# Other tiles made the mixed ones, accumulating weight copies for half of them, five output buffers instead of three, and an index bound on the second transfers

### Which function is being tuned?

```python
x = x + tanh(g_xattn) * xattn(ctx_512, layernorm(x), Wq, Wk, gamma)
x = x + tanh(g_ffn)   * ffn(layernorm(x), ...)

def ffn(x):                     # T = 2048 tokens, D = 512, I = 256, E = 8 experts, top 2
    shared = silu(x @ shared_gate_w) * (x @ shared_up_w) @ shared_down_w
    top_val, top_idx = top_k(x @ router_w, 2)
    probs = zeros.at[token, top_idx].set(sigmoid(top_val))
    xin = probs.T[:, :, None] * x
    gate, up = split(einsum('etd,edf->etf', xin, gate_up_w), 2)
    h = silu(gate) * up
    return shared + einsum('eti,eid->etd', h, down_w).sum(over experts)
```

### What does the change do?

- The mixed tiles are now 9, 12, 14, 17, 19, 22, 24, 27, 29 (9, 11, 13, 15, 18, 21, 24, 27, 30 before). The staging copies and second transfers move with them.
- Where a mixed tile lies three tiles behind the last (`far`), its four gate and up copies on VectorE are written as a multiplication by 1 with an accumulated sum that nothing reads, and they are issued two and two with a gate between, instead of four in a row.
- From job 26 (tile 10) on, y has five buffers in turn: two of `y_sb`, one of `tmp`, two of `x2`.
- The second transfers have a bound of T - 1 on the index, with out-of-range rows left out and no error; no mixed scatter waits for the earlier second transfers any more.

```diff
-    MIXED = (9, 11, 13, 15, 18, 21, 24, 27, 30)
+    MIXED = (9, 12, 14, 17, 19, 22, 24, 27, 29)
...
-    Y_FROM = 26
+    Y_FROM, Y_TURN = 26, (0, 2, 3, 4, 1)
...
+    def far(m):
+        return m > 0 and MIXED[m] - MIXED[m - 1] > 2
...
-        return j % 2 if j < Y_FROM else (j - Y_FROM) % 3
+        return j % 2 if j < Y_FROM else Y_TURN[(j - Y_FROM) % len(Y_TURN)]
...
-            return y_sb[:, y_slot(j)] if y_slot(j) < 2 else tmp[:, 0, :]
+            return (y_sb[:, 0], y_sb[:, 1], tmp[:, 0, :], x2[:, 2, :], x2[:, 3, :])[y_slot(j)]
...
                 if m is not None:
-                    if m:
-                        pool.wait_ge(doubles_out, 16 * m)
                     pool.wait_ge(scatter_ready, 1)
...
                 G.indirect_dma_start(out=out[:, :], out_offset=bass.IndirectOffsetOnAxis(ap=idx_d[:, m:m + 1], axis=0),
-                                     in_=y_at(job_of("M", t)), in_offset=None, compute_op=ALU.add
+                                     in_=y_at(job_of("M", t)), in_offset=None, compute_op=ALU.add,
+                                     bounds_check=T - 1, oob_is_err=False
                                      ).then_inc(doubles_out, 16)
...
             scatter(29)
             scatter(30)
+            scatter_doubles(29)
             scatter(31)
-            scatter_doubles(30)
             scatter(32)
             scatter(33)
...
-                if y_slot(j) == 2 and k is None:
+                if y_slot(j) >= 2 and k is None:
                     act.wait_ge(scatter_ready, 1)
...
-                V.tensor_copy(unit_gu[:, g], w_gu[:, bass.ds(e * (DC * F2), DC * F2)]).then_inc(gu_staged, 1)
+                w = w_gu[:, bass.ds(e * (DC * F2), DC * F2)]
+                if far(m):
+                    V.tensor_scalar(unit_gu[:, g], w, 1.0, None, ALU.mult, ALU.add,
+                                    accum_out=stage_sum[:, g:g + 1]).then_inc(gu_staged, 1)
+                else:
+                    V.tensor_copy(unit_gu[:, g], w).then_inc(gu_staged, 1)
...
             stage_up(3, 0)
             stage_up(3, 1)
+            weight_of(16)
+            gate(31)
             stage_up(3, 2)
             stage_up(3, 3)
-            weight_of(15)
-            gate(30)
-            weight_of(16)
-            gate(31)
```

More of the change, by code:

```diff
@@ L87, in flamingo_gated_block @@
     NJ = len(JOBS)
-    Y_FROM = 26
-    assert Y_FROM % 2 == 0
+    Y_FROM, Y_TURN = 26, (0, 2, 3, 4, 1)
     def mixed_at(j):
@@ L222, in flamingo_gated_block @@
         p_t = sb("p_t", [P, XG])
+        stage_sum = sb("stage_sum", [P, 4])
         p_junk = sb("p_junk", [P, XG, E])
@@ L663, in _ @@
             scatter(12)
-            scatter_doubles(11)
             gather(17)
             scatter(13)
+            scatter_doubles(12)
             gather(18)
             scatter(14)
-            scatter_doubles(13)
             gather(19)
             scatter(15)
+            scatter_doubles(14)
             gather(20)
             scatter(16)
-            scatter_doubles(15)
             gather(21)
@@ L678, in _ @@
             scatter(18)
+            scatter_doubles(17)
             gather(23)
             scatter(19)
-            scatter_doubles(18)
             gather(24)
             scatter(20)
+            scatter_doubles(19)
             gather(25)
@@ L687, in _ @@
             scatter(22)
-            scatter_doubles(21)
             gather(27)
             scatter(23)
+            scatter_doubles(22)
             gather(28)
@@ L1044, in _ @@
             turned_h(28)
-            stage_down(2, 0)
-            stage_down(2, 1)
             silu_of(29)
@@ L1050, in _ @@
             turned_h(29)
-            stage_down(2, 2)
-            stage_down(2, 3)
+            stage_down(2, 0)
+            stage_down(2, 1)
             silu_of(30)
@@ L1056, in _ @@
             turned_h(30)
-            stage_down(3, 0)
-            stage_down(3, 1)
+            stage_down(2, 2)
+            stage_down(2, 3)
             silu_of(31)
@@ L1062, in _ @@
             turned_h(31)
-            stage_down(3, 2)
-            stage_down(3, 3)
+            stage_down(3, 0)
+            stage_down(3, 1)
             silu_of(32)
@@ L1068, in _ @@
             turned_h(32)
-            stage_down(4, 0)
-            stage_down(4, 1)
+            stage_down(3, 2)
+            stage_down(3, 3)
             silu_of(33)
@@ L1074, in _ @@
             turned_h(33)
-            stage_down(4, 2)
-            stage_down(4, 3)
             silu_of(34)
@@ L1080, in _ @@
             turned_h(34)
+            stage_down(4, 0)
+            stage_down(4, 1)
             silu_of(35)
@@ L1084, in _ @@
             turned_h(35)
-            stage_down(5, 0)
-            stage_down(5, 1)
+            stage_down(4, 2)
+            stage_down(4, 3)
             silu_of(36)
@@ L1090, in _ @@
             turned_h(36)
-            stage_down(5, 2)
-            stage_down(5, 3)
+            stage_down(5, 0)
+            stage_down(5, 1)
             silu_of(37)
@@ L1096, in _ @@
             turned_h(37)
+            stage_down(5, 2)
+            stage_down(5, 3)
             silu_of(38)
@@ L1100, in _ @@
             turned_h(38)
-            stage_down(6, 0)
-            stage_down(6, 1)
             silu_of(39)
@@ L1106, in _ @@
             turned_h(39)
-            stage_down(6, 2)
-            stage_down(6, 3)
+            stage_down(6, 0)
+            stage_down(6, 1)
             silu_of(40)
@@ L1112, in _ @@
             turned_h(40)
+            stage_down(6, 2)
+            stage_down(6, 3)
             silu_of(41)
@@ L2300, in _ @@
             stage_up(1, 1)
+            weight_of(11)
+            gate(26)
             stage_up(1, 2)
             stage_up(1, 3)
-            weight_of(11)
-            gate(26)
             weight_of(12)
             gate(27)
+            weight_of(13)
+            gate(28)
             stage_up(2, 0)
@@ L2310, in _ @@
             stage_up(2, 3)
-            weight_of(13)
-            gate(28)
             weight_of(14)
             gate(29)
+            weight_of(15)
+            gate(30)
             stage_up(3, 0)
             stage_up(3, 1)
+            weight_of(16)
+            gate(31)
             stage_up(3, 2)
             stage_up(3, 3)
-            weight_of(15)
-            gate(30)
-            weight_of(16)
-            gate(31)
+            weight_of(17)
+            gate(32)
+            weight_of(18)
+            gate(33)
             stage_up(4, 0)
@@ L2326, in _ @@
             stage_up(4, 3)
[L2327 to L2330, removed]
             weight_of(19)
             gate(34)
+            weight_of(20)
+            gate(35)
             stage_up(5, 0)
             stage_up(5, 1)
+            weight_of(21)
+            gate(36)
             stage_up(5, 2)
             stage_up(5, 3)
[L2337 to L2340, removed]
             weight_of(22)
             gate(37)
+            weight_of(23)
+            gate(38)
             stage_up(6, 0)
@@ L2346, in _ @@
             stage_up(6, 3)
-            weight_of(23)
-            gate(38)
             weight_of(24)
@@ L2354, in _ @@
             stage_up(7, 1)
+            weight_of(26)
+            gate(41)
             stage_up(7, 2)
             stage_up(7, 3)
-            weight_of(26)
-            gate(41)
             weight_of(27)
```

### What did one profiled run look like?

One profiled execution on the slowest core, in us unless ns is written; L12 is line 12 of the kernel. 1 busy time (PEld: TensorE's weight loads), 2 busy tenths in 40 slices (PEclk: granted clock), 3 DMA queues, 4 the chain that ended last, 5 costly groups with the idle time before them and its releaser, 6 DMA issues.

```text
span 400.0 us, 6568 instructions
## 1 busy us (share of the span) xinstructions
PE 363.2 (91%) x2024; PEld 202.2 (51%) x2026; DVE 230.3 (58%) x820; ACT 210.9 (53%) x412; POOL 148.0 (37%) x123
## 2 busy tenths in 40 slices
PE   8957789989999999999999999699999999989930
PEld 4413478557845688558776433234444444434610
DVE  1799999899998689852737455245325151502100
ACT  2595878485762696353222473556645546363310
POOL 2200121120624331222305447367475665555241
PEclk9987999999999999999999999899999999999975
DMA  7999970284767542358333654646573846567444
GB/s 220 383 387 382 391 249 2 26 223 149 212 94 196 165 71 36 52 141 179 39 43 72 93 104 69 113 84 86 100 116 71 132 73 114 84 109 118 63 52 52
DMA packets 30649, 53.48 MB, mean 134 GB/s; under 512 B 4758, under 2 KB 8086, under 8 KB 30614
## 3 DMA queue, kind: packets, MB, share of 16 engines
q0 software_dynamic: 11216, 24.52, 38.7%
q1 hardware_dynamic: 19110, 28.40, 20.3%
q10 hardware_dynamic: 288, 0.13, 0.1%
HBM read 28.60 MB, written 24.45 MB: 133 GB/s over the span
## 4 chain that ended last, share of the span: by engine, by line
PE 34%; DMA 26%; issue 15%; DVE 11%; ACT 5%; POOL 4%; POOLq 1%; SPq 1%; ACTq 0%; DVEq 0%
DMA out_dram<-y_sb,idx 11%; PE gate_up L1329 11%; PE down L1375 8%; DMA out_dram<-y_sb,tmp 7%; DMA out_dram<-tmp 6%; PE gate_up L1340 6%; DMA xs<-in_x_dram 2%; PE gate_up L1336 2%; DVE ge_words L1762 2%; ACT junk L732 1%; PE front L1205 1%; PE turned_x L1309 1%; POOL xg L566 1%; ACT x L769 1%; DVE top L1803 1%
## 5 line engine op out<-in xcount | busy, mean ns | idle before, releaser
L1340 PE MATMUL gate_up<-w_gu,xT 128*128 x192 | 87.0, 597 | 0.0
L1329 PE MATMUL gate_up<-xT,w_shgu 128*128 128x128 f32 x544 | 63.8, 276 | 1.1 <-ACT xT L780 1.1
L1329 PEld LDWEIGHTS gate_up<-xT,w_shgu 128*128 128x128 f32 x544 | 62.2, 192 | 3.6 <-issue 2.3
L592 POOL DMA_INDIRECT out_dram<-y_sb,idx x22 | 41.6, 1893 | 55.7 <-ACT y_sb L836 19.9
L2097 DVE SCALAR_TENSOR_TENSOR h<-gate_up,p_t,silu 128x256 f32<-128x256 f32 x33 | 15.9, 482 | 72.7 <-ACT silu L803 63.7
L566 POOL DMA_INDIRECT xg<-x_rows,idx x34 | 39.2, 1153 | 43.7 <-DMA x_rows<-payl 13.5
L1340 PEld LDWEIGHTS gate_up<-w_gu,xT 128*128 128x128 f32 x192 | 35.2, 192 | 36.3 <-issue 36.3
L1375 PE MATMUL down<-w_dn,hT 128*128 x100 | 47.7, 603 | 3.2 <-ACT hT L812 3.2
L836 ACT ACTIVATE y_sb<-down,gates 128x512 f32<-128x512 f32 x42 | 28.8, 688 | 38.8 <-PE down L1375 23.2
L2068 DVE COPY sim<-w_gu 128x2048 f32 x36 | 42.1, 1228 | 1.6 <-issue 1.0
L732 ACT ACTIVATE junk<-sim,probe 128x512 int8<-128x512 f32 x44 | 31.2, 713 | 14.8 <-DVE probe L1753 7.9
(11 more groups left out here) (237 smaller groups left out, 527.8 us busy)
## 6 DMA issues: line engine op xcount, KB each, us to landing
w_gu<-in_L_ffn_gate_up_w_dram SPq DMA_DIRECT2D x8, 1024.0 KB, 11.5
xs<-in_x_dram SPq DMA_DIRECT2D x4, 1024.0 KB, 7.6
w_dn<-in_L_ffn_down_w_dram SPq DMA_DIRECT2D x8, 512.0 KB, 11.3
out_dram<-xs SPq DMA_DIRECT2D x4, 1024.0 KB, 6.8
x_rows<-x SPq DMA_DIRECT2D x4, 1024.0 KB, 5.2
out_dram<-y_sb POOLq DMA_DIRECT2D x16, 256.0 KB, 4.6
w_gu<-in_ctx_dram SPq DMA_DIRECT2D x4, 256.0 KB, 5.8
xg<-x_rows,idx POOLq DMA_INDIRECT x34, 4.3
```

What stands on the lines that cost most here:

```text
L592: G.indirect_dma_start(out=out[0:2 * N, :] if t < EARLY else out[:, :], out_offset=bass.IndirectOffsetOnAxis(ap=rows, axis=0), in_=y_at(j) ...
L1329: mm = TE.matmul(g_b[j % 2][:, f * P:(f + 1) * P], w_shgu[:, c, f * P:(f + 1) * P], xT[:, x_slot(j), c], start=(c == 0), stop=(c == DC - 1))
L1340: mm = TE.matmul(g_b[j % 2][:, :], xT[:, x_slot(j), c], w_gu[:, bass.ds(experts[n] * (DC * F2) + c * F2, F2)], start=(c == 0), stop=(c == ...
```

### How long did it take before?

| what | value |
|---|---|
| time, median of 3 runs | 399.69 us (398.49 to 400.45) |
| the profiled execution's own time | 401.78 us |
| its span | 400.0 us |
| TensorE matmul busy | 363.2 us (91%) |
| VectorE, ScalarE, GpSimd busy | 230.3, 210.9, 148.0 us |
| TensorE busy in 260 to 280, 280 to 300, 320 to 340, 360 to 380 us | 20.00, 19.86, 20.00, 20.00 us |
| TensorE busy in 240 to 260 us, its granted clock there | 16.76 us, 0.91 |
| gate and up matmuls of two whole-expert tiles in a row begin at | 363.20 and 369.29 us |
| one VectorE TENSOR_SCALAR of 128x512 f32 (line 2088) | 0.49 us |

### What did the forecast say?

TensorE, gapless from 260 us at about 6.1 us a tile, sets the pace; without stalls it ends at 378.3 instead of 383.1 us. Last scatter near 380.2 plus 9.45 gives 389.7; predicted 390.0 us, range 386.5 to 395.5.

### Did it help?

The edit saved 2.9% of the run time.

| | before | after |
|---|---|---|
| median | 399.09 us (397.75 to 400.45, 4 runs) | 387.26 us (386.88 to 388.03, 4 runs) |
| ratio, with 95% interval | | 0.9709 (0.9673 to 0.9746) |
| profiled execution, its span | 401.78, 400.0 us | 387.37, 385.6 us |
| VectorE busy, GpSimd busy | 230.3, 148.0 us | 246.6, 141.6 us |
| all transfers | 53.48 MB, 30649 packets, 4758 of them under 512 B | 51.15 MB, 30649 packets, 5900 of them under 512 B |

The kernel is 11.8 us faster. The two profiled spans differ by 14.4 us, since the profiled execution of before (401.78 us) was slower than any of the four timed ones; what follows about places in time is read from the spans.

What follows compares the result with a forecast made beforehand.

Steps and rivals of the forecast that it cites:

- the sum: Whole kernel: TensorE ends at 378.3 us, last scatter goes out near 380.2, 9.45 us more gives 389.7.
- a tail that follows from them: After TensorE's last matmul: last scatter issued about 1.9 us behind it, near 380.2 us, instead of 7.4 us.
- the stall near 254 us: ScalarE held tile 11's y 7.82 us for tile 9's second transfer, TensorE idle 3.15 us; five buffers save 3.9 us.
- two idle pieces: TensorE near 355 us: two idle pieces, together 1.0 us, claimed to go with five buffers.
- The chain of scatters catches up: GpSimd's tail: scatters without a second transfer between follow every 5.46 us, less than TensorE's 6.1, so the lag goes.
- From the last scatter's issue to the end: End of the span: 9.45 us from the last scatter's issue, taken from the kernel before.
- The accumulating copies take about 2.0 us: VectorE: about 2.0 us instead of 1.228; two between gates are 4 us where four copies were 4.9.
- The rival: Accumulating copies of 3 us or more hold 8 gates and TensorE 1 us each, chain stays late: 402 us; slower 0.07.

### Why was the prediction right on the time and wrong on the cause?

The forecast was 390.0 us (386.5 to 395.5), against 399.69; it was 387.26 against 399.09. The direction and the size held. That the size did is in part luck: the sum gave the whole gain to the five buffers and a tail that follows from them, 400.0 to 389.7 us on the scale of the span (385.6 was measured), and the buffers alone gave nothing. The main cause of the measured outcome is the index bound on the second transfers, which the sum did not price at all. Without it (and with the wait that full transfers need, of each mixed scatter for the second transfers before it) the otherwise changed kernel took 394.19 us, with 6 (by the ratios) to 7 us of the 11.8 lost. With that wait kept in and the bound there, it took 389.25 us, so the bound alone is worth 5 to 6 us. Added together with the dropped wait to a kernel that had only the five buffers, it brought 398.88 down to 390.90 us. By the bound 1142 of 1152 rows were left out and a second transfer landed 3.1 us after its issue instead of 5.2. Some 4.7 us of the gain stand without the bound (394.19 against 398.88 us for the kernel before with five buffers); they come from the accumulating copies and the new places of the mixed tiles together, and were not separated further.

1. *Five buffers end the stall near 254 us, and with it TensorE ends 4.8 us earlier.* This step failed. Five buffers alone did end that stall, and the time stayed at 398.88 us: TensorE waited 5.4 us for gathered rows in place of it. A gather is issued by GpSimd in the same order of work as the scatters, and wherever a scatter had to wait for a full second transfer the ordered chain was set back: at four such scatters the spacing to the one before was 7.7 to 8.0 us with five buffers alone, and 5.5 to 5.8 with the bound added and the wait dropped. The y buffers were only the first place where the lateness of that chain was felt. With the bound in place the buffers do count a little: going back to three cost TensorE one wait of 1.90 us, and the time was 388.79 us (ratios 0.9727 and 0.9709, with intervals that overlap).

2. *The stall costs 3.9 us, and two idle pieces 1.0 us.* The stretch from the y of tile 10 to TensorE's end shrank by 7.25 us (141.88 to 134.63), not 4.9 (which the sum took as 4.8). Part of the missing size is the clock: after the idle 3.15 us its granted value was 0.51 and 0.64 in two pieces of 2 us, and besides the four down matmuls the next eight took 4.32 instead of 3.60 us. The idle pieces and the slower matmuls that the timeline names add up to about 5.9 us; the other 1.4 us were not traced to single instructions. Of the two idle pieces near 355 us, one (0.37 us) waited for gathered rows already in the kernel before, so it was no wait for a buffer.

3. *The chain of scatters catches up, since without second transfers between scatters follow every 5.46 us against TensorE's 6.1.* The outcome is right, and its reason was put down to the wrong part. The nine second transfers are still there. Full ones, with five buffers in use, left the last scatter 6.62 us behind TensorE's last matmul; short ones left it 1.08 us behind (1.9 was forecast, 7.42 was measured before). At the four mixed scatters close behind a second transfer the spacing was 7.6 to 7.8 us with full transfers, which they had to wait for, 5.6 to 6.1 with bounded ones and the same wait, and 5.4 to 5.8 with bounded ones and no wait. From tile 11 to tile 29 the chain so took 6.33 us a tile without bound and 5.84 in the changed kernel, against TensorE's 6.04, which is the difference between falling behind it and keeping up with it.

4. *From the last scatter's issue to the end takes 9.45 us.* It took 9.06.

5. *The accumulating copies take about 2.0 us, and gates aren't held longer by them.* (A gate is VectorE's product of silu(gate) and up for a tile.) They took 2.28 us, and holding of gates cost TensorE nothing: with plain copies TensorE's stretch was the same to 0.01 us. But they do something: with plain copies the kernel took 390.25 us, and the last scatter went out 3.50 us behind TensorE, while GpSimd's issue of a transfer took 2.17 us beside plain copies and 1.56 beside accumulating ones, and GpSimd was busy for 150.5 us against 141.6. The slower copy disturbs the engine that carries the chain less. The Trainium skill, "SBUF — State Buffer", section "Who interferes with whom", says that a VectorE copy in a two-port mode locks GpSimd out of a port pair that both share, and that a `tensor_scalar` which also writes out its accumulator isn't of this kind. These traces agree (copies at 1.22 us with slow issues beside them, accumulating ones at 2.28 us with issues of the usual length). The gain of 2 to 3 us lies at the edge of what the intervals tell apart.

6. *The rival: accumulating copies of 3 us or more hold gates, and the bounded transfers take GpSimd as long as before.* Its first half did not happen. Its second half did, 1.55 us for an issue either way, and did no harm: the time was won between issue and landing, not on GpSimd.

Beside the bound, the new places of the mixed tiles gave nothing by themselves: with the old ones, plain copies, five buffers and the bound the kernel took 390.90 us, with the new ones 390.25. Beside full second transfers this was not tried. Whether the dropped wait for second transfers is worth something beside the bound stays open between 0 and about 2 us: with only that wait put back the ratio to before was 0.9712, against 0.9709, and the four scatters that it holds took 1.3 us more in all. The bound was never run alone in the kernel before.

### What carries over to other kernels?

Where one engine issues gathers and an ordered chain of scatters, compare the chain's spacing with the compute engine's pace, places with an extra transfer included: here a few places of 7.8 us made the chain 6.3 us a tile on average, late against TensorE's 6.0, and with 5.5 us there it kept up at 5.8; more buffers only moved the wait elsewhere. Rows that are written to a dump area were not free here: leaving them out by a bound on the index was worth 5 to 6 us of 399. Read the tail as the distance from the last matmul to the last issue, since it tells at once whether the chain or the compute sets the end.

### What was not expected of the hardware?

- Rows left out by the bound still make packets: the count stayed at 30649, with 1142 more of them under 512 B. A second transfer with nearly nothing to move still took 3.1 us from issue to landing.
- The issue of a second transfer, 1.55 us otherwise, took 2.17 to 3.11 us beside plain VectorE copies of 128x2048 f32 in the kernel whose copies are all plain, and with the same time on TensorE the last scatter then went out 2.4 us later behind its end.
- An idle time of 3.15 us on TensorE was followed by about 4 us at a granted clock of 0.51 to 0.64, while one of 1.90 us near the same place, in the kernel with three buffers and the bound, left it at 1.00.
